# A decoder layer on one core: the preparation's loads, clears and first inputs rearranged, and every second expert tile turned by VectorE

## The edit

Preparation: the loads that only cross-attention needs (three weights, three biases) move to SyncE in the self-attention block, and the 16 loads of the convolution's taps are split between SyncE and ScalarE. The first two inputs are requested in the preparation, and the buffers `kpad` and `vbd` are cleared there. The activation table of Exp is loaded ahead while ScalarE waits, and that of Silu at the end of cross-attention. Experts: a tile of even number arrives as four transfers that lay its 32-column stripes on 32 partitions each, as 32x32 squares, and a fifth for weight and token number; VectorE's 32x32 transpose then makes the turned tile in one instruction. Tiles of odd number go as before.

```diff
@@ self_attention
-            for e in range(2):
-                for p in range(2):
-                    load(2 * e + p, p)
+            for name, to in (("Wq", "xwq"), ("Wk", "xwk"), ("Wv", "xwv")):
+                sp.dma_start(consts[to][:], dram["L0_xattn_" + name]).then_inc(cross_w, 16)
...
+            for p in range(2):
+                load(2 + p, p)
...
+            sp.wait_ge(cross_w, 6 * 16)
...
-            for p in range(2):
-                nc.gpsimd.memset(kpad[p][:], 0.0).then_inc(zeroed, 1)
...
-            act.wait_ge(zeroed, 4)
...
-            for p in range(2):
-                nc.vector.memset(vbd[p][:], 0.0)
...
@@ prepare
+        def load_taps(engine, heads):
+            for i in heads:
+                engine.dma_start(consts["cw"][DH * i:DH * i + DH, :, :],
+                                 dram["L0_attn_conv_w"][:, i, :].unsqueeze(0).to_broadcast([DH, H, KS])
+                                 ).then_inc(taps_w, 16)
...
             sp.dma_start(gate_w[:], dram["L0_ffn_gate_w"]).then_inc(attn_w, 16)
-            for name, to in (("Wq", "xwq"), ("Wk", "xwk"), ("Wv", "xwv")):
-                sp.dma_start(consts[to][:], dram["L0_xattn_" + name]).then_inc(cross_w, 16)
-            sp.wait_ge(cross_w, 48)
+            sp.dma_start(x_in[0][:], x_tiles[:, 0:XG, :]).then_inc(x_landed[0], 16)
+            load_taps(sp, range(H // 2, H))
+            sp.dma_start(x_in[1][:], x_tiles[:, XG:2 * XG, :]).then_inc(x_landed[1], 16)
...
-            for i in range(H):
-                act.dma_start(consts["cw"][DH * i:DH * i + DH, :, :],
...
-            act.wait_ge(small, 8 * 16)
-            act.wait_ge(taps_w, H * 16)
+            load_taps(act, range(0, H // 2))
...
+            act.preload_act_table(ACT.Exp)
+            act.wait_ge(small, 5 * 16)
...
+            for p in range(2):
+                nc.gpsimd.memset(kpad[p][:], 0.0)
...
+            for p in range(2):
+                nc.vector.memset(vbd[p][:], 0.0)
...
@@ cross_attention
+            nc.scalar.mul(consts["xbq"], consts["xbq"], scale)
...
+            act.preload_act_table(ACT.Silu)
...
@@ experts
-                    sp.dma_start(row[s][:], rows[bass.ds(at, WT), :]).then_inc(landed[s], 16)
+                    if s % 2 == 1:
+                        sp.dma_start(row[s][:], rows[bass.ds(at, WT), :]).then_inc(landed[s], 16)
+                        return
+                    part = rows[bass.ds(at, WT), :].rearrange("(i r) c -> r i c", r=SQ)
+                    for j in range(D // SQ):
+                        sp.dma_start(squares[s // 2][SQ * j:SQ * j + SQ, :, :],
+                                     part[:, :, SQ * j:SQ * j + SQ]).then_inc(landed[s], 16)
+                    sp.dma_start(row[s][:, D:RW], rows[bass.ds(at, WT), D:RW]).then_inc(landed[s], 16)
...
-                if t is not None:
+                if t is not None and s % 2 == 1:
                     x_transpose(t, s)
...
-                if t is not None:
+                if t is not None and s % 2 == 1:
                     copy_xT(t, s % 2)
...
+            def turn(t, s):
+                dve.wait_ge(landed[s], 10 * (t - s) + 80)
+                need(dve, h3_mm, t - 1)
+                nc.vector.transpose(xT[s % 2][:], squares[s // 2][:].rearrange("p i c -> p (i c)")).then_inc(xT_sb[0], 2)
...
                     fetch_w13(t, s % 2)
+                    if s % 2 == 0:
+                        turn(t, s)
```

More of the change, by code:

```diff
@@ L27 @@
 BT = P // S
+XG = 4
 PAIRS = H // 2
@@ L63, in stage, with self_attention @@
     return u
-def self_attention(nc, ps, consts, dram, x_all):
-    TG = 4
+def self_attention(nc, ps, consts, dram, x_all, x_in, x_landed, kpad, vbd):
+    TG = XG
     UNITS = T // TG
@@ L82, in sem @@
             return ctx.enter_context(nc.semaphore(name))
-        x_in = [tile(f"x_in{p}", [P, TG, D]) for p in range(2)]
         xT = [tile(f"xT{p}", [P, TG * P]) for p in range(2)]
         qT = [tile(f"qT{p}", [P, TG * P]) for p in range(2)]
-        kpad = [tile(f"kpad{p}", [P, NB, S + 2]) for p in range(2)]
         near = [tile(f"near{h}", [P, NB, HH, S]) for h in range(2)]
@@ L92, in self_attention @@
         far = [tile(f"far{h}", [P, NB, FAR, S]) for h in range(2)]
-        vbd = [tile(f"vbd{p}", [P, PAIRS, NB, 2, DH + 1]) for p in range(2)]
         probs = [tile(f"probs{g}", [P, 2 * HH, S]) for g in range(2)]
@@ L117, in self_attention @@
         ps_x = ps[:, 7, :]
-        x_landed = [sem(f"x_landed{p}") for p in range(2)]
-        zeroed, xb_done = sem("zeroed"), sem("xb_done")
+        xb_done, cross_w = sem("xb_done"), sem("cross_w")
         xT_mm, xT_sb = sem("xT_mm"), sem("xT_sb")
@@ L154, in load @@
                 sp.dma_start(x_in[p][:], x_tiles[:, bass.ds(TG * u, TG), :]).then_inc(x_landed[p], 16)
-            for e in range(2):
-                for p in range(2):
-                    load(2 * e + p, p)
+            for name, to in (("Wq", "xwq"), ("Wk", "xwk"), ("Wv", "xwv")):
+                sp.dma_start(consts[to][:], dram["L0_xattn_" + name]).then_inc(cross_w, 16)
+            for name in ("bq", "bk"):
+                sp.dma_start(consts["x" + name], dram["L0_xattn_" + name].unsqueeze(1)).then_inc(cross_w, 16)
+            sp.dma_start(consts["xbv"], dram["L0_xattn_bv"].unsqueeze(0).to_broadcast([P, D])).then_inc(cross_w, 16)
+            for p in range(2):
+                load(2 + p, p)
             with sp.Fori(2, UNITS // 2) as two:
@@ L580, in _, with prepare @@
             skewed(dve, UNITS, LAG, START, body)
-def prepare(nc, ps, consts, dram):
+def prepare(nc, ps, consts, dram, x_in, x_landed, kpad, vbd):
     with ExitStack() as ctx:
@@ L602, in prepare @@
         attn_w = sem("attn_w")
-        cross_w = sem("cross_w")
         zero, identity_made, bv_made = sem("zero"), sem("identity"), sem("bv_made")
@@ L607, in prepare @@
         bias_mm = sem("bias_mm")
+        x_tiles = dram["x"].rearrange("(t b) s e -> (b s) t e", b=BT)
         block = ctx.enter_context(nc.Block())
@@ L621, in _ @@
             sp.dma_start(gate_w[:], dram["L0_ffn_gate_w"]).then_inc(attn_w, 16)
-            for name, to in (("Wq", "xwq"), ("Wk", "xwk"), ("Wv", "xwv")):
-                sp.dma_start(consts[to][:], dram["L0_xattn_" + name]).then_inc(cross_w, 16)
-            sp.wait_ge(cross_w, 48)
+            sp.dma_start(x_in[0][:], x_tiles[:, 0:XG, :]).then_inc(x_landed[0], 16)
+            load_taps(sp, range(H // 2, H))
+            sp.dma_start(x_in[1][:], x_tiles[:, XG:2 * XG, :]).then_inc(x_landed[1], 16)
         @block.scalar
         def _(act):
-            for name, to in (("L0_attn_bo", "bo"), ("L0_xattn_bv", "xbv")):
-                act.dma_start(consts[to], row(dram[name])).then_inc(small, 16)
             act.dma_start(bvs[:], column(dram["L0_attn_bv"])).then_inc(small, 16)
             act.dma_start(bqs[:, 0:1], column(dram["L0_attn_bq"])).then_inc(small, 16)
-            act.dma_start(bqs[:, 1:2], column(dram["L0_xattn_bq"])).then_inc(small, 16)
             act.dma_start(consts["bk"], column(dram["L0_attn_bk"])).then_inc(small, 16)
-            act.dma_start(consts["xbk"], column(dram["L0_xattn_bk"])).then_inc(small, 16)
+            load_taps(act, range(0, H // 2))
             act.dma_start(consts["cb"], row(dram["L0_attn_conv_b"])).then_inc(small, 16)
-            for i in range(H):
-                act.dma_start(consts["cw"][DH * i:DH * i + DH, :, :],
-                               dram["L0_attn_conv_w"][:, i, :].unsqueeze(0).to_broadcast([DH, H, KS])
-                               ).then_inc(taps_w, 16)
-            act.wait_ge(small, 8 * 16)
-            act.wait_ge(taps_w, H * 16)
-            nc.scalar.mul(consts["bq"], bqs[:, 0:1], 1.0 / float(np.sqrt(np.float32(DH))))
-            nc.scalar.mul(consts["xbq"], bqs[:, 1:2], 1.0 / float(np.sqrt(np.float32(D)))).then_inc(ready, 1)
+            act.dma_start(consts["bo"], row(dram["L0_attn_bo"])).then_inc(small, 16)
+            act.preload_act_table(ACT.Exp)
+            act.wait_ge(small, 5 * 16)
+            nc.scalar.mul(consts["bq"], bqs[:, 0:1], 1.0 / float(np.sqrt(np.float32(DH)))).then_inc(ready, 1)
             act.wait_ge(turned, 6)
@@ L679, in _ @@
                     nc.vector.memset(consts["upto"][:, e, e + 1:], 0.0)
-            dve.wait_ge(small, 8 * 16)
+            for p in range(2):
+                nc.vector.memset(vbd[p][:], 0.0)
+            dve.drain()
+            for p in range(2):
+                for k in range(2):
+                    nc.vector.memset(vbd[p][64 * k:64 * k + 64, :, :, k, DH:DH + 1], 1.0)
+            dve.wait_ge(small, 5 * 16)
             dve.wait_ge(taps_w, H * 16)
@@ L1335, in experts @@
     HID, OUT = 2, 3
+    SQ = 32
     with ExitStack() as ctx:
@@ L1341, in sem @@
             return ctx.enter_context(nc.semaphore("f_" + name))
+        squares = [tile(f"squares{s}", [P, P // SQ, SQ]) for s in range(0, SLOTS, 2)]
         row = [tile(f"row{s}", [P, RW]) for s in range(SLOTS)]
@@ L1353, in experts @@
```

(22 more changed lines are left out.)

## The program it belongs to

```python
x = _layernorm(x + self_attention(x))     # 16 heads of 8; scores of all heads mixed by a 3-tap convolution, then softmax
x = _layernorm(x + cross_attention(x, ctx))                     # one head of 128
scores = x @ gate_w.T                                           # 8 experts
mult1, mult2, idx = _sparse_mixer_top2(scores, 0.01)
for e in range(8):
    w_tok = mult1 * (idx[:, 0] == e) + mult2 * (idx[:, 1] == e)
    h = _silu(x @ w1[e].T) * (x @ w3[e].T)                      # 512 hidden
    out = out + w_tok[:, None] * (h @ w2[e].T)
x = _layernorm(x + out)
```

## The kernel as it stood

| what | value |
|---|---|
| median of 3 runs | 1173.74 us (1172.59 to 1173.8) |
| the profiled execution, its time / its span | 1174.37 us / 1172.6 us |
| PE busy, of the span | 1024.0 us, 87% |
| DVE, ACT, POOL busy, of the span | 72%, 65%, 48% |
| preparation, 0 to 16 us: PE busy, DMA share | 2.08 us, 0.23 |
| most of the experts, 762 to 1140 us: PE busy, granted clock, DMA share | 369.69 of 378 us, 0.99, 0.20 |
| tile loads of the experts | 135, 65.0 KB each, 1.8 us from issue to landing |

### Its profile

How to read it: one execution, slowest core, us unless ns; L and a number is a source line. 1 busy time by engine, 2 the same in 40 slices (tenths; PEclk the granted TensorE clock), 3 DMA queues, 4 the chain that set the end, 5 groups by cost and what they waited for, 6 DMA issues and landing times. The chain is left out here.

```text
span 1172.6 us, 29528 instructions
## 1 busy us (share of the span) xinstructions
PE 1024.0 (87%) x9223; PEld 765.4 (65%) x9223; DVE 841.5 (72%) x2225; ACT 760.2 (65%) x1432; POOL 563.8 (48%) x769
## 2 busy tenths in 40 slices
PE   2799999999999999768787844999999999999965
PEld 1355555555555555545555534999999999999921
DVE  2799999999999999426777775565656566666547
ACT  2688888888888888456766554555555555555526
POOL 2545555555555555002666676244444444444434
PEclk9799999999999999878787757899999999999988
DMA  2000000000000000042333111111111111111167
GB/s 49 10 11 10 10 10 9 9 9 9 9 9 9 9 0 1 1 135 69 92 120 99 49 51 62 47 51 46 47 46 47 45 49 45 46 47 45 35 191 242
DMA packets 70808, 55.11 MB, mean 47 GB/s; under 512 B 11206, under 2 KB 63568, under 8 KB 70752
## 3 DMA queue, kind: packets, MB, share of 16 engines
q1 hardware_dynamic: 50560, 33.13, 10.1%
q0 software_dynamic: 8416, 16.93, 4.3%
q10 hardware_dynamic: 11776, 4.36, 1.4%
HBM read 32.68 MB, written 22.16 MB: 47 GB/s over the span
## 5 line engine op out<-in xcount | busy, mean ns | idle before, releaser
L495 DVE SCALAR_TENSOR_TENSOR near<-ps,c_cw,near 128x512 f32<-128x512 f32 x256 | 177.3, 743 | 21.8 <-ACT near L403 21.8
L1479 DVE TENSOR_TENSOR f_hidden<-ps,f_silu 128x512 f32<-128x512 f32 x135 | 93.4, 692 | 130.1 <-ACT f_silu L1454 112.9
L1386 POOL DMA_INDIRECT results<-f_y,f_place x135 | 134.9, 999 | 33.6 <-POOL f_gate L1384 19.9
L1449 ACT COPY f_w<-w_all 128x512 f32 x135 | 83.5, 619 | 98.4 <-PE ps L1424 97.4
L271 PE MATMUL ps<-near,qT 128*64 128x512 f32 x512 | 138.1, 618 | 10.5 <-DVE near L503 10.5
L872 POOL DMA_INDIRECT rows<-row,to x128 | 124.3, 971 | 42.2 <-issue 40.7
L1410 PE MATMUL ps<-f_xT,f_w 128*128 128x128 f32 x1080 | 144.2, 277 | 0.0
L1415 PE MATMUL ps<-f_xT,f_w 128*128 128x128 f32 x1080 | 143.5, 276 | 0.0
L1424 PE MATMUL ps<-f_w,f_hidden 128*128 128x128 f32 x1080 | 142.7, 275 | 0.0
L177 POOL TENSOR_TENSOR near<-kpad,c_cw 128x1024 f32<-128x1024 f32 x64 | 121.9, 1926 | 28.8 <-ACT kpad L384 28.8
L1410 PEld LDWEIGHTS ps<-f_xT,f_w 128*128 128x128 f32 x1080 | 133.1, 194 | 0.0
(11 more groups left out here) (208 smaller groups left out, 1902.1 us busy)
## 6 DMA issues: line engine op xcount, KB each, us to landing
f_row<-rows SPq DMA_DIRECT2D x135, 65.0 KB, 1.8
c_parts<-results SPq DMA_DIRECT2D x16, 512.0 KB, 5.1
w_natural<-in_L_ffn_w SPq DMA_DIRECT2D x24, 256.0 KB
x_in<-in_x SPq DMA_DIRECT2D x16, 256.0 KB, 2.8
ctx_in<-in_ctx SPq DMA_DIRECT2D x16, 256.0 KB, 3.2
out<-c_done ACTq DMA_DIRECT2D x16, 256.0 KB, 4.9
results<-f_y,f_place POOLq DMA_INDIRECT x135, 2.3
rows<-row,to POOLq DMA_INDIRECT x128
```

The costliest lines, as they stand in the source:

```text
L495: nc.vector.scalar_tensor_tensor(out=near[half][:, :, j, :], in0=ps_k, scalar=consts["cw"][:, o, 1:2], in1=near[half][:, :, j, :], op0=ALU ...
L1386: pool.indirect_dma_start(results, bass.IndirectOffsetOnAxis(place[s][:, 0:1], 0), y[s][:], None, bounds_check=last_place, oob_is_err=Fals ...
L1449: nc.scalar.copy(w2[p][:], w_all[:, bass.ds(at + 2 * F, F)]).then_inc(w2_copied, 1)
L1479: nc.vector.tensor_tensor(hidden[p][:], ps_3[p], silu[p][:], ALU.mult).then_inc(hidden_done, 1)
```

## Timing with the edit

Faster: a run takes 1.0% less time than it did.

| | before | after |
|---|---|---|
| median of 5 runs | 1172.69 us (1171.7 to 1173.8) | 1160.71 us (1160.08 to 1162.01) |
| span of the profiled execution | 1172.6 us | 1160.0 us |
| ratio after / before | | 0.9898, 95% interval 0.9884 to 0.9911 |

The account below looks back on a forecast made before the run. The prediction took the un-overlapped preparation ahead of self-attention and saturated TensorE in the experts as the bounds: 1173.7 - 8.4 - 7.6 + 1.6 = 1159.3 us, range 1155.0 to 1164.0 us.

Parts of the forecast that it names:

- The start of self-attention: Ahead of self-attention: fewer loads in the wait and input requested early put TensorE's first transpose near 10.4 us, 8.4 us earlier.
- The 5.6 us that the prediction gave to issues and the table load: Preparation: about 3.1 us of tap issue and some 2.5 us of other issues and the table load go.
- The work behind the first transpose: Pipeline behind TensorE's first transpose: it moves along whole with the 8.4 us lead.
- The experts' steady work: Experts, TensorE saturated: dropping the 0.11 us transpose in 68 even tiles saves 7.6 us.
- VectorE's new instruction: Experts: one more VectorE instruction per second tile, estimated at 0.3 us, hidden in about 0.8 us idle a tile.
- The start of the experts: First loads of the experts: five transfers ahead of the second row instead of one cost about 1.6 us once.
- The early load of the Silu table: Silu table preloaded before the experts: it was hardly on TensorE's path; no term in the sum.
- The strongest way to the other side: Experts: 128-byte pieces make loads the pace; pairs at 5.9 us cost 22 us, time 1187 us; chance of slower 0.05.

## Afterwards

### Why the prediction was right

The main cause of the 12 us is two separate savings on TensorE's path: it starts self-attention 6.6 us earlier (8.0 us by the experts' first load), and each pair of expert tiles holds it 0.11 us less. The preparation's part alone took the kernel from 1171.89 to 1165.48 us, the experts' part alone to 1167.04 us; the two gains, 6.4 and 4.9 us, come within the intervals to the whole.

**The start of self-attention (forecast 8.4 us, measured 6.6 us, and 1.3 us more that were not forecast).** The prediction said that nothing overlaps ahead of self-attention, and that fewer loads in the wait and an early request of the input bring the first transpose from 18.77 to about 10.4 us. The mechanism holds: the last work of the preparation moved from 15.34 to 11.47 us (3.9 us), and the transposes follow it without waiting for a transfer (2.7 us; with the requests put back, the first transpose was 2.7 us later). The 5.6 us that the prediction gave to issues and the table load came as forecast: ScalarE's last issue ended at 6.41 instead of 10.78 us, 4.4 us earlier, and the table load of 1.28 us moved into the wait. What the sum left out is the wait for the small loads after the last issue, which it so took as unchanged. Before, ScalarE went on 12.14 - 10.78 = 1.4 us after its last issue, with the table load:

```profile
12.14 1.28 ACT L644 ACT_TABLE_LOAD   x1 [12.01 <-DMA c_cw<-in_L_attn_conv_w]
```

The change puts the 64 KB broadcast of the bias last; its issue ended at 5.95 + 0.46 = 6.41 us, and ScalarE went on at 9.66 us, 3.25 us later. Those 1.9 us are about what the first transpose is short of the forecast (1.8 us). Requesting the broadcast first gave only 0.75 us of it back, since other small loads land at 8.92 and 9.20 us. What share the table load and the clears have was not tried apart.

**The work behind the first transpose, forecast to move along whole.** It did not move whole: the lead of 6.6 us at the first transpose is 7.9 us at ScalarE's first copy of `outT`, the first unit's attention output. TensorE waits about 10 us for VectorE's first taps and restarts at the low clock (granted 0.50, 1.2 of 2.4 GHz). In the traces the granted clock rose to full 5.6 us after this restart before and 3.1 us after it with the change, which brings the work behind it 1.2 us forward. No term of the forecast held this. It is luck that it makes up for most of what the start fell short: at the experts' first load the lead is 8.0 us, near the forecast 8.4 us. In the kernel that requests the bias broadcast first the clock rose after 5.5 us, and its lead of 0.75 us was gone there; in the one that requests the inputs late it rose after 5.6 us. What decides this was not tried. So gains of a microsecond ahead of this restart cannot be read from the end time alone.

**The experts' steady work (forecast 7.6 us, measured 7.3 us).** The prediction took TensorE as saturated and priced a transpose at 0.11 us. From first to last `f_hidden` (the hidden values that VectorE multiplies for each tile) the stage takes 366.2 us instead of 373.5 us, 7.3 us less; in the other kernels it took 365.4 to 366.1 us with the squares and 372.9 us without, so the figure is good to some 0.8 us. With a meaningless transpose put on TensorE in each even tile the stage took 372.7 us and the kernel 1168.02 us, 7.3 us more than the changed one. That the 0.27 us copy of ScalarE went as well contributed nothing that could be seen. VectorE's new instruction takes 0.30 us, as estimated, and is hidden. The Trainium skill says in "VectorE: DVE Perf Modes", section on the three transpose paths, that VectorE turns 32x32 blocks only and that its instruction does not make a full 128x128 transpose; here the loads place the blocks, and 304 ns of VectorE then give the whole turned tile.

**The start of the experts (forecast 1.6 us lost, measured 2.1 us).** From the first load to the first `f_hidden` it takes 9.2 us instead of 7.1 us, since SyncE spends 3.2 us on the first tile's transfers before it comes to the row that TensorE waits for. With the squares given to the odd tiles this became 6.7 us, and the kernel took 1158.49 us. The early load of the Silu table had no part that could be seen: with the preparation's part alone, which has it too, it took 7.0 us.

**The strongest way to the other side did not come.** It was that pieces of 128 bytes let the loads pace the experts. The DMA share in the steady stretch rose only from 0.17 to 0.23, at 47 and 48 GB/s, and TensorE was busy throughout. The Trainium skill ("DMA: Bandwidth & Descriptors", Specifications) gives 512 bytes as the least transfer for line rate. The trace has no rate for these pieces alone. The larger share at nearly the same bytes agrees with pieces that cost the DMA engines more, and loads which run tiles ahead left room for it.

Sum of the leads in the traces: 6.6 + 1.4 - 2.1 + 7.3 - 0.6 = 12.6 us. The last term is what follows the last `f_hidden`, the final block above all: 59.4 us before, 60.0 us after. In the six other kernels it took 59.0 to 59.7 us, so this is no effect that the change can be shown to have. The sum is of the two profiled executions; by the medians the gain is 12.0 us.

### What to carry to other kernels

In a block that only fetches constants, count the time from the last request to its landing as a term of its own: here it grew from 1.4 to 3.25 us when requests were taken away and a broadcast came last. Requesting the slow ones (broadcasts) first gave 0.75 us at the first transpose, not told apart in the end time; requesting the next stage's inputs there gave 2.7 us. On an engine that is busy 300 of 300 us, price a removed instruction by its start-to-start slot (0.11 us), not by its latency in the trace (0.27 us), and prove it by putting the slot back. When a cheaper path needs more requests, leave the first item of the pipeline on the short path.

### What the runs showed of the hardware

- TensorE restarts at the low clock (granted 0.50) after its wait of some 10 us for the first taps, and the time until the granted clock rose to full differed between the eight traces: 3.1 us (three), 3.9 us (one) and 5.5 to 5.6 us (four). Four of these kernels, with 3.1 (three times) and 3.9 us, have the same code up to there, and two of them restarted at the same 28.9 us, so the difference does not need a change in the kernel. It moved the work behind by up to 1.2 us.
- Four requests of 0.5 to 8 KB and one of 64 KB land 2.3 to 3.7 us after issue in the changed preparation, longer than the 1.9 us median of the experts' 65 KB tile loads. In the changed self-attention three plain loads of 64 KB land 1.9 to 2.0 us after issue and a 64 KB broadcast 3.2 us: here a broadcast, or a column of single elements, was not cheap for being small.
- A load of the activation table takes 1.28 us, and the next ACTIVATE starts right at its end (12.14 + 1.28 us, then 13.43 us before the change).
